# Attention stacks built on chip from two half-precision parts in two partition halves, with plain reduces for the row maxima

### What is the reference?

```python
def _L0_xattn_ref(x, ext_mem, W_attn, b_attn, W_proj, b_proj):
    qkv = x @ W_attn + b_attn
    q, k, v = jnp.split(qkv, 3, axis=2)
    q, k, v = (to_heads(q), to_heads(k), to_heads(v))
    mem_k = to_heads(ext_mem)
    k = jnp.concatenate([mem_k, k], axis=2)
    v = jnp.concatenate([mem_k, v], axis=2)
    att = jnp.einsum('bhtd,bhsd->bhts', q, k) * (1.0 / np.sqrt(HEAD_DIM))
    att = jnp.where(full_mask[None, None], att, -jnp.inf)
    att = jax.nn.softmax(att, axis=-1)
    y = jnp.einsum('bhts,bhsd->bhtd', att, v)
    return y.transpose(0, 2, 1, 3).reshape(B, T, C) @ W_proj + b_proj
...
x = x + _L0_xattn_ref(_layernorm(x, axis=-1), ctx_1024, ...)
x = x + _L0_ffn_ref(_layernorm(x, axis=-1), ...)   # x@ternary(W_fc), gelu, layernorm, @ternary(W_proj)
```

### What does the change do?

Queries and keys are scaled by powers of two and split into two fp16 parts instead of three bf16 parts; a head's stack has 48 rows (three part products) and, for the scores, two rows more for the negated maximum. Two heads stand one above the other, in partitions 0 to 63 and 64 to 127. The stacks of all heads and the values stay in on-chip memory and are placed there by DMAs from the parts: nothing of them goes to HBM and there is one copy, not two. The power of two is found from bounds on the weights at the start. The causal mask of the maxima's tiles is added in PSUM by two small matmuls per tile, and VectorE's masked maximum becomes a plain `tensor_reduce` of the bank; short tiles of two heads share a bank, so a group has 48 tiles, not 56. The unit of work is half a group (4 heads x 512 queries), the longer half first, and a static estimate (`DUE`) sets where the maxima's tiles stand between score steps. All loops are unrolled. Normalisation of the tokens, and the ternary weights, move from VectorE to GpSimd. The projection and normalisation of the first chunk, which stood inside the last group's slot, stand behind the attention.

```diff
-PAIRS = [(0, 0), (0, 1), (0, 2), (1, 0), (1, 1), (2, 0)]
-KR = len(PAIRS) * HD
-KM = KR + 3
+ROWS = 3 * HD
+ROWM = ROWS + 2
+HALF = 64
+Q_PARTS, K_PARTS = (0, 0, 1), (1, 0, 0)
+CORDER = (1, 0)
+HALVES = [(g, c) for g in range(NG) for c in CORDER]
...
+def units_of(c):
+    out = []
+    for i in range(c * TT, (c + 1) * TT):
+        n = MEM + P * (i + 1)
+        plain, rest = n - P, n
+        if n <= CH // 2:
+            parts = [([(0, 0, n), (1, 0, n)], 0, n - P)]
+        elif n <= CH:
+            parts = [([(p, 0, n)], 0, n - P) for p in range(2)]
...
+        else:
+            parts = [([(p, 0, CH)], 0, None) for p in range(2)]
+            parts += [([(p, CH, plain - CH)], 1, None) for p in range(2)]
+            parts += [([(p, plain, P) for p in range(2)], 2, 0)]
+        out += [(i, e, *u) for u in parts for e in range(2)]
+    return out
...
+        qs = [sb(f"qs{b}", [P, CB, PR, CH], F16) for b in range(B)]
+        ks = [sb(f"ks{b}", [P, PR, SP], F16) for b in range(B)]
+        vs = [sb(f"vs{b}", [P, KB, NH, 2 * HD]) for b in range(B)]
...
+            def stack_chunk(n):
+                b, c = n // CB, n % CB
+                for m in (0, 2, 1, 3):
+                    sp.wait_ge(lo_done, 2 * KD * n + m + 1)
+                    for r in range(3):
+                        for e in range(2):
+                            rows = slice(HALF * e + HD * r, HALF * e + HD * (r + 1))
+                            pairs = slice(4 * (m % KD), 4 * (m % KD) + 4)
...
+                            sp.dma_start(dst, parts[m][e:P:2, part, :]).then_inc(qk_st[m], 16)
...
+                    sp.dma_start(qs[g // GB][HALF * e + ROWS:HALF * e + ROWM, c, 2 * (g % GB):2 * (g % GB) + 2, :],
+                                 mrows[c][4 * TT * e:4 * TT * (e + 1), :]).then_inc(mr_ld[c], 16)
...
-                    dve.tensor_tensor_reduce(junk[local % MXB][:, 0:w], MX[local % MXB][:, 0:w], window[:, start:start + w],
-                                             1.0, LOWEST, ALU.add, ALU.max, mpart[c][:, h, ti, slot_:slot_ + 1])\
-                        .then_inc(mx_read, 1)
+                dve.tensor_reduce(mpart[c][:, e, first:first + len(segs), i % TT, slot],
+                                  MX[k % MXB][:, 0:len(segs) * w].rearrange("p (a s) -> p a s", s=w),
+                                  AX.X, ALU.max).then_inc(mx_read, 1)
...
-                pe.matmul(MX[local % MXB][:, 0:w], stq_m[par][0:KR, h, qi * P:(qi + 1) * P],
-                          stk_m[par][0:KR, h, key:key + w], start=True, stop=True).then_inc(mx_full, 1)
+                i, e, segs, slot, diag = u
+                rows = slice(HALF * e, HALF * e + ROWS)
+                for a, (p, key, w) in enumerate(segs):
+                    pair = 2 * (g % GB) + p
+                    ins = pe.matmul(bank[:, a * w:(a + 1) * w], qs[g // GB][rows, c, pair, i % TT * P:(i % TT + 1) * P],
+                                    ks[g // GB][rows, pair, key:key + w], start=(a == 0),
+                                    stop=(diag is None and a == len(segs) - 1), skip_group_check=True)
+                if diag is not None:
+                    cols = bank[:, 0:len(segs) * w].rearrange("p (a s) -> p a s", s=w)
+                    mrow = slice(HALF * e, HALF * (e + 1))
+                    pe.matmul(cols[:, :, diag:diag + P], ma[0][mrow, :], mb[0][mrow, 0:len(segs), :], start=False,
+                              stop=False, skip_group_check=True)
+                    ins = pe.matmul(cols[:, :, diag + HALF:diag + P], ma[1][mrow, :], mb[1][mrow, 0:len(segs), :],
+                                    start=False, stop=True, skip_group_check=True)
+                ins.then_inc(mx_full, 1)
...
+            def scores(n, p):
+                hf, j, col, tok, w = STEPS[n]
+                g, c = HALVES[hf]
+                rows = P if j < KB - 1 else LAST
+                if n == FIRST[hf] and p == 0:
+                    pe.wait_ge(mr_ld[c], 32 * (hf // 2 + 1))
+                if n > 0:
+                    pe.wait_ge(pr_ready[p], n)
+                pair = 2 * (g % GB) + p
+                for e in range(2):
+                    part = slice(HALF * e, HALF * e + ROWM)
+                    ins = pe.matmul(SC[p][0:rows, e, 0:w], ks[g // GB][part, pair, j * P:j * P + rows],
+                                    qs[g // GB][part, c, pair, col:col + w], start=True, stop=True)
+                ins.then_inc(sc_full[p], 1)
...
+            for n in range(NS):
...
+                for p in range(2):
+                    while done < DUE[n][p]:
...
+                        max_item(done)
+                        done += 1
+                    scores(n, p)
+                if n >= LAG:
+                    pv(n - LAG)
...
+            project(0)
+            turn_norm(0)
             hidden(0)
-            pe.wait_ge(y_ready[1], PRIME + NG)
-            with pe.Fori(1, NC) as n:
+            for n in range(1, NC):
                 project(n)
```

More of the change, by code:

```diff
@@ L46 @@
 NG = B * GB
+PR = NH // 2
 S = MEM + T
@@ L96, with selected @@
[L96 to L99, removed]
-MXB = 3
[L103 to L123, removed]
+def selected(n):
+    return sum(d is not None for d in DIAG[:n + 1])
@@ new lines @@
+UNITS = [units_of(c) for c in range(CB)]
+SLOTS = 3
+MXB = 3
+ROWS_LAG = 4
+ITEMS = []
+for _hf, (_g, _c) in enumerate(HALVES):
+    for _n, _u in enumerate(UNITS[_c]):
+        ITEMS.append((_hf, _u))
+        if _hf > 0 and _n == ROWS_LAG - 1:
+            ITEMS.append((_hf - 1, None))
+ITEMS.append((NHF - 1, None))
+NI = len(ITEMS)
+ROWS_ITEM = [ITEMS.index((hf, None)) for hf in range(NHF)]
+LAST_UNIT = [max(k for k, it in enumerate(ITEMS) if it[0] == hf and it[1]) for hf in range(NHF)]
+_at, _item_at, _half_at = 0.0, [], {}
@@ new lines @@
+for _k, (_hf, _u) in enumerate(ITEMS):
+    _item_at.append(_at)
+    _at += 0.3 if _u is None else 0.17 + sum(w for _, _, w in _u[2]) / 960.0
+    _half_at[_hf] = _at
+DUE, _at, STEP_AT = [], 0.0, []
+for _n, _st in enumerate(STEPS):
+    if _n in FIRST:
+        _at = max(_at, _half_at[_st[0]] + 3.5)
+    STEP_AT.append(_at)
+    _due = []
+    for _p in range(2):
+        _due.append(sum(a < _at + 1.0 for a in _item_at))
+        _at += 0.2 + _st[4] * 2 / 1200.0
+    DUE.append(_due)
+for _hf in range(NHF):
+    DUE[FIRST[_hf]][0] = max(DUE[FIRST[_hf]][0], ROWS_ITEM[_hf] + 1)
@@ L124, with bank_before @@
+for _n in range(1, NS):
+    DUE[_n][0] = max(DUE[_n][0], DUE[_n - 1][1])
+    DUE[_n][1] = max(DUE[_n][1], DUE[_n][0])
+SPLIT_AT = [min(n for n in range(NS) if DUE[n][1] > LAST_UNIT[hf] + 1) if hf and DUE[NS - 1][1] > LAST_UNIT[hf] + 1
+            else 0 for hf in range(NHF)]
 PB = 4
 LAG = 2
+QKB = [2, 3, 4, 5] * 2 + [2, 3] * 4
+VVB = [6, 7] * 4 + [6] * 8
+def bank_before(banks, k):
+    return max((x for x in range(k) if banks[x] == banks[k]), default=None)
 def build(nc, x, ctx_in, w_attn, b_attn, w_proj, b_proj, w_fc, ln_w, ln_b, w_out, out):
-    q_scr = nc.dram_tensor("q_scr", [NG, HG, HD, 3, T], BF16).ap()
@@ new lines, in build @@
+        yraw = room(free_q, 0, (KD, CH))
+        ynT = room(free_q, KD * CH, (KD, CH))
+        rwide = room(free_q, 2 * KD * CH, (KD, CH))
+        xb = room(free_q, 3 * KD * CH, (TT, D))
+        x2 = room(free_k, 0, (TT, D))
+        x2c = room(free_k, TT * D, (TT, D))
+        o_t = room(free_k, 2 * TT * D, (TT, D))
+        hi = room(free_k, 3 * TT * D, (KD, CH), F16)
+        lo = room(free_k, 3 * TT * D + KD * CH // 2, (KD, CH), F16)
+        gel = [free_v[:, j * CH:(j + 1) * CH] for j in range(HJ)]
@@ L243, in build @@
         sq = probs
-        halves = [sb(f"halves{i}", [P, CH]) for i in range(2)]
-        ssq = sb("ssq", [P, CH])
+        halves = [free_t[:, i * CH:(i + 1) * CH] for i in range(2)]
+        ssq = free_t[:, 2 * CH:3 * CH]
+        t1 = room(free_t, 3 * CH, (2, D))
         moments = [sb(f"moments{i}", [P, 2, 2]) for i in range(2)]
@@ L529, in store @@
                     sp.dma_start(out_ch[n][:, tiles, :], o_t[:, tiles, :]).then_inc(o_st, 16)
-            with sp.Fori(2, NC) as n:
+            for n in range(2, NC):
                 load_chunk(n)
@@ L635, in _ @@
-            with pool.Fori(0, NG // 2 - 1) as i:
-                slot(i, 0)
-                slot(i, 1)
-            slot(NG // 2 - 1, 0)
-            slot(NG // 2 - 1, 1, last=True)
-            pool.wait_ge(cc_read, 2)
+                pool.tensor_tensor(rs[0][:, :], ve[0][:, :], nhalf[:, :], ALU.pow).then_inc(rs3, 1)
+            for n, (hf, j, col, tok, w) in enumerate(STEPS):
+                for later in range(1, NHF):
+                    if SPLIT_AT[later] == n:
+                        split_max(later)
+                if DIAG[n] is None:
+                    continue
+                a, dw = DIAG[n]
+                rows = P if j < KB - 1 else LAST
+                for p in range(2):
+                    pool.wait_ge(pr_ready[p], n + 1)
+                    part = probs[n % PB][0:rows, 2 * p:2 * p + 2, a:a + dw]
```

(115 more changed lines are left out.)

1037 lines of the change are left out of this document (450 added, 587 removed).

### What did one profiled run look like?

One profiled execution on the slowest core, in us unless ns is written; L12 is line 12 of the kernel. 1 busy time (PEld: TensorE's weight loads), 2 busy tenths in 40 slices (PEclk: granted clock), 3 DMA queues, 4 the chain that ended last, 5 costly groups with the idle time before them and its releaser, 6 DMA issues.

```text
span 517.4 us, 9943 instructions
## 1 busy us (share of the span) xinstructions
PE 455.9 (88%) x2550; PEld 219.2 (42%) x2550; DVE 373.2 (72%) x1207; ACT 243.1 (47%) x335; POOL 151.0 (29%) x275
## 2 busy tenths in 40 slices
PE   2977787989999899999799898998899899898985
PEld 1444443533333233333333332332233676666655
DVE  4468778987989779899589897797033948668362
ACT  2512126235667557676366665565767114050130
POOL 4142433013132121231131321211344417273240
PEclk9989898878999979999789999699799899899898
DMA  7477999929929849489199297017440403100001
GB/s 266 134 240 247 115 294 198 182 47 178 143 71 161 126 126 134 93 157 129 57 179 140 85 154 125 10 35 184 114 154 27 120 27 112 52 20 0 20 20 41
DMA packets 52868, 60.98 MB, mean 118 GB/s; under 512 B 6837, under 2 KB 38111, under 8 KB 51935
## 3 DMA queue, kind: packets, MB, share of 16 engines
q1 hardware_dynamic: 52830, 60.59, 56.2%
HBM read 29.86 MB, written 17.66 MB: 92 GB/s over the span
## 4 chain that ended last, share of the span: by engine, by line
PE 45%; DMA 19%; issue 11%; DVE 7%; SPq 7%; POOL 6%; ACT 4%; DVEq 0%; POOLq 0%; ACTq 0%
DMA m_scr<-mrows 13%; PE ps L1136 12%; PE ps L1202 10%; PE ps L1186 9%; PE ps L1263 6%; DMA stq_e<-m_scr 3%; PE ps L1252 3%; SPq L416 2%; PE ps L1072 2%; DMA k_scr<-probs 2%; SPq L417 2%; POOL stk_m L605 2%; DVE junk L902 2%; ACT probs L762 1%; POOL probs L651 1%
## 5 line engine op out<-in xcount | busy, mean ns | idle before, releaser
L902 DVE CUSTOM_DVE_ANT_0 junk<-ps,window 128x512 bf16<-128x512 f32 (+3 forms) x448 | 225.4, 545 | 40.3 <-PE ps L1136 35.6
L762 ACT ACTIVATE probs<-ps 128x1024 f32<-128x1024 f32 (+4 forms) x224 | 168.6, 792 | 90.3 <-PE ps L1202 89.0
L1136 PE MATMUL ps<-stk_m,stq_m 96*128 96x512 bf16 (+3 forms) x448 | 151.2, 349 | 17.9 <-DMA stq_e<-m_scr 9.4
L1202 PE MATMUL ps<-stq_e,stk_e 99*128 99x512 bf16 (+4 forms) x448 | 129.1, 348 | 4.6 <-DMA stq_e<-m_scr 2.0
L626 POOL TENSOR_SCALAR_AFFINE_SELECT probs<-probs 128x256 f32<-128x256 f32 (+3 forms) x160 | 58.2, 367 | 225.0 <-ACT probs L762 222.7
L1186 PE MATMUL ps<-probs,vst 128*32 128x512 f32 (+5 forms) x896 | 94.5, 507 | 0.0
L1136 PEld LDWEIGHTS ps<-stk_m,stq_m 96*128 96x128 bf16 x448 | 45.0, 101 | 111.3 <-DVE mpart L902 75.2
L1202 PEld LDWEIGHTS ps<-stq_e,stk_e 99*128 99x128 bf16 x448 | 43.3, 105 | 40.9 <-ACT probs L762 11.8
L1263 PE MATMUL ps<-w,stk_e 128*128 128x257 f32 x128 | 33.7, 409 | 4.1 <-DVE t L1016 3.1
L902 DVE DVE_READ_ACCUMULATOR2_ANT mpart<- 128x1 f32 x448 | 37.0, 83 | 0.0
L1072 PE MATMUL ps<-xnT,wqkv 128*128 128x512 f32 x64 | 33.0, 676 | 3.9 <-ACT xnT L694 3.9
(11 more groups left out here) (108 smaller groups left out, 390.9 us busy)
## 6 DMA issues: line engine op xcount, KB each, us to landing
stk_m<-k_scr SPq DMA_DIRECT2D x48, 137.6 KB, 8.8
stk_e<-stk_m SPq DMA_DIRECT2D x8, 825.8 KB, 10.2
stq_m<-q_scr SPq DMA_DIRECT2D x48, 128.0 KB, 9.0
stq_e<-stq_m SPq DMA_DIRECT2D x8, 768.0 KB, 5.8
x_a<-in_x SPq DMA_DIRECT2D x8, 512.0 KB, 5.2
v_scr<-vtile SPq DMA_DIRECT2D x16, 256.0 KB, 4.2
vst<-v_scr SPq DMA_DIRECT2D x8, 512.0 KB
y_scr<-ystage SPq DMA_DIRECT2D x16, 256.0 KB, 3.6
```

The source lines that it names most:

```text
L762: act.activation(probs[(NS * u + s) % PB][0:rows, 2 * k:2 * k + 2, 0:w], SC[k][0:rows, :, 0:w], ACT.Exp, scale=HD ** -0.5).then_inc(pr_rea ...
L902: dve.tensor_tensor_reduce(junk[local % MXB][:, 0:w], MX[local % MXB][:, 0:w], window[:, start:start + w], 1.0, LOWEST, ALU.add, ALU.max, ...
L1136: pe.matmul(MX[local % MXB][:, 0:w], stq_m[par][0:KR, h, qi * P:(qi + 1) * P], stk_m[par][0:KR, h, key:key + w], start=True, stop=True).th ...
L1202: ins = pe.matmul(SC[k][0:rows, h % 2, 0:w], stk_e[u][0:KM, h, j * P:j * P + rows], stq_e[u][0:KM, h, tok:tok + w], start=True, stop=True)
```

### How long did it take before?

| | before |
|---|---|
| time, median of 3 runs (lowest to highest) | 512.13 us (509.68 to 520.27) |
| span of the profiled execution | 517.4 us |
| TensorE matmul busy | 455.9 us (88%) |
| VectorE busy | 373.2 us (72%) |
| ScalarE busy | 243.1 us (47%) |
| GpSimd busy | 151.0 us (29%) |
| VectorE, max of a tile with mask (line 902), 448 tiles | 225.4 us, and 37.0 us reading the accumulator |
| ScalarE, exponentials (line 762), 224 | 168.6 us |
| TensorE, tiles for maxima / scores / times values (lines 1136, 1202, 1186) | 151.2 / 129.1 / 94.5 us |
| DMA moved, packets | 60.98 MB, 52868 |

### What was expected?

The prediction took VectorE and TensorE together to bound the attention before, and needed TensorE below 30 us a group after. It summed 512.1 - 54 (attention) - 10 (start) + 14 (end) - 7 (unrolling) = 455 us, range 428 to 490.

### Faster or slower?

New time over old: 1.303, so slower.

The changed kernel takes 669.22 us (median of 4 runs, 663.95 to 670.09), the kernel before 513.91 us in the same comparison: a ratio of 1.303, 95% interval 1.292 to 1.313. It is slower by 30%, where 455 us (428 to 490) was forecast.

What follows compares the result with a forecast made beforehand.

Steps and rivals of the forecast that it cites:

- three terms: Parts of the forecast sum: attention 54 us less, start 10 us earlier, end 14 us more with perhaps 7 us given back.
- 261 us, 54 less: First tile for maxima to last product: 244 us for eight groups, 5 of last chunk, 12 behind the last half's maxima.
- 10 us earlier: Start: no stack stores and loads, but a scale to find, GpSimd normalising and many small DMAs; 10 us saved, an estimate.
- 30.5 us, 244 us for eight: Attention: VectorE's 27.1 us of reduces a group, with small operations and some of today's idle time, makes 30.5 us.
- the way to a slower kernel: Attention: partition halves run in turn, mask matmuls add 4 us to 34 us a group; about 525 us; slower 0.06.
- This needs TensorE to fall below 30 us a group: Attention: condition of the forecast, that scores of the two partition halves run side by side, like the products' four column strips.
- 34 us for the kernel before: TensorE's attention work a group: 10.2 wide steps of 1.14 us maxima tiles, 1.14 us scores and 1.06 us products.
- some 0.4 us of queue for each of many small DMAs: Start: queue cost of each small DMA, named as a cost against the saving there.
- 14 us more; unrolling gives back perhaps 7 us: End: first chunk's projection and normalisation leave the last slot, adding 14 us; unrolling returns perhaps 7 us.

### Why was the prediction wrong?

**The main cause.** Most of the slowdown was not in the work that was changed, but in what stood around it. Of 151 us, 79 lie before the first scores and 61.5 in the attention (from the first scores to the last product). The largest single cause that a run isolated is TensorE's wait for the copy that empties the one bank of sums: the change had moved it one step or more later in ScalarE's order, and with it put one step earlier the kernel took 612.2 us, not 669.2, and the attention 290.6, not 344.5, against 283.0 before. Second is the start: reordering the DMA issues gave 25 us (644.6 us), and leaving out three quarters of the fold of the layer norm's weight and bias a further 9 to 13. Third is TensorE's clock: with 64 rows read in place of 48 and 50 the kernel took 651 us, 18 less.

**Against the sum of the forecast.** It had three terms. From the first tile for maxima to the last product it put 261 us, 54 less than before; measured were 423.3 (110.8 to 534.1 us), 108 more. It put the start 10 us earlier; the first tile came 32 us later. It put 7 us more behind the attention, and 10.2 were measured. So of the 207 us by which these terms were short, 162 lie in the first and 42 in the start.

**"30.5 us, 244 us for eight": VectorE sets the pace.** The price of VectorE's work was right: 26.6 us a group were measured for the reduces and 27.1 forecast. The step that failed is that VectorE would therefore set the pace. TensorE did, at 43 us a group (344.5/8), with VectorE busy 194 of the 344.5 us. One part is the wait for the bank: 31.4 us in 15 waits, 54 us of the attention with what it drew behind it, where the kernel before had waited 0.4 us. The forecast took the sum of each engine's work and did not follow the one bank that all the products go to. It named no such wait, neither in the sum nor as the way to a slower kernel, and it allowed VectorE 3.4 us a group beside the reduces without a reason why its idle time would not grow: it was 19 us a group ((344.5 - 194)/8). With the copy put back a step the attention still took 36 us a group, TensorE busy for 90% of it and VectorE for 67%.

**"This needs TensorE to fall below 30 us a group": the two partition halves side by side.** TensorE was busy 286 us of the attention, about 36 us a group. The forecast's 34 us for the kernel before added 1.14 us for four tiles and 1.14 us for four scores, from a row that shows scores alone; taken in turn in one step at the full clock the eight took 1.92 us (193.69 to 195.61 us). TensorE was busy 33.3 us a group there, so the total came near by luck. Yet in the changed kernel the halves did run side by side. A full tile for maxima and two full scores took 0.60 us in the kernel after, at full clock:

```profile
247.26 0.39 PE L1057 MATMUL ps<-ks,qs 48*128 48x512 f16 x1
247.26 0.60 PE L1100 MATMUL ps<-qs,ks 50*128 50x512 f16 x2
247.79 1.06 PE L1116 MATMUL ps<-probs,vs 128*32 128x512 f32 x8
```

The tile and the first score start in the same instant; in the kernel before such a pair started 0.22 us apart (230.13 and 230.35 us), and the three together took 0.82 us. What the forecast left out is the clock at which this runs: 0.72 in the attention in place of 0.92. The runs with more rows show one reason: the same matmuls, with nearly the same standstills at the boundaries (31.7 and 28.3 us for 31.4), were granted 0.78 with 64 rows and 0.95 with all 128, where each tile is the sum of two heads and they run one after the other. The standstills are another: with the copy one step earlier and 48 and 50 rows the clock was 0.80. The saving of the halves and the lower clock cancelled: 344.5 us with side by side and 0.72, 345.5 us with neither.

Of the clock the Trainium skill, in TensorE: Matmul & The Clock Gate, Part 1: The HAM clock gate, says that a block gates it by how busy TensorE has recently been. By its rule a TensorE without gaps returns to the full clock. This trace does not bear that out for the stretch from 236 to 244 us, in which TensorE had no gap and stayed at 0.50.

**"10 us earlier": the start.** The first tile for maxima came 32 us later and the first scores 79 us later. The forecast named the queue, "some 0.4 us of queue for each of many small DMAs", and never multiplied. A stack piece took 0.63 us and a piece of the values about 0.8; 96 stack pieces, 32 of the values and 24 of the context are roughly 60 + 26 + 15 = 101 us in one queue. Nor did it ask what stands behind them: the next chunk's tokens, and the values whose buffer the next chunk needs. With the queue reordered the scores started at 163.2 us in place of 189.6. The second thing missed is what the new program puts directly ahead of the first scores, the fold's 32 fp32 matmuls: 27.8 us at a clock of 0.50. The kernel before had them between 90.7 and 108.6 us, at a median of 0.38 us each, and TensorE waited another 1.15 us for the maxima's rows behind them. With all 128 rows read in the tiles between them they took 17.8 us; leaving 24 of them out brought the first scores forward by 15.3 us. Normalising the last chunk ahead of the ternary weights on GpSimd did not bring them forward.

With the issues reordered, the key stacks issued from a second queue and three quarters of the fold left out, the first scores came at 146.3 us: 43 of the 79 us. The other 36 stay open, 16 ahead of the first tile for maxima and 20 between it and the first scores. The trace holds longer chains there (scales that must be found first, values that land 19 us after their issue), but none was taken away in a run.

**The end: "14 us more; unrolling gives back perhaps 7 us".** Measured were 10.2 us more in all. This part was right in kind and near in size.

**The way to a slower kernel that the forecast named, one half after the other and the mask's matmuls, 525 us.** That is not what happened. With the halves one after the other the kernel took 657 us, no more than the 669 with them side by side. The mask's 384 small matmuls were not left out in any run, so what they cost is not shown; in the kernel after they hold 3.3% of the chain of waits in the attention, 11 us, where the forecast had 4 us a group.

### What carries over to other kernels?

A change that makes the bounding engine lighter also changes the order in which the others get their work: look for single buffers (here one bank of sums) that one engine must empty before another goes on, check at which step the emptying stands before and after the change, and put it ahead of work that can wait. Count DMA issues times their time in the queue, and look at what is queued behind them, before counting their bytes: this change halved the bytes and lost time. A contraction cut to fewer rows of TensorE can be paid for in its clock: two halves side by side gained nothing here over one after the other.

### What did the runs show of the hardware?

- TensorE at 1.2 GHz while busy without a gap: 8.00 of 8 us busy at a granted clock of 0.50, with operands of 48 and 50 rows mixed with products of 128 rows. With 48 and 50 rows the attention's clock was 0.72, with 64 rows 0.78, with 128 rows 0.95; with 48 and 50 rows and the wait for the bank gone it was 0.80.
- The plain reduce of a full PSUM bank kept VectorE busy 0.644 us a tile, as long as the masked maximum before (0.644 us); the latter's accumulator read (0.083 us) was all that the plain form saved.
- Two compares and a subtraction over 2048 columns took GpSimd 5.4, 5.4 and 4.1 us. VectorE had taken 1.28 and 2.35 us for the same weights in two instructions.
- An issue of a small DMA held SyncE's or ScalarE's queue for 0.6 us. With the key stacks issued by ScalarE and the rest by SyncE, the first scores came at 161.6 us against 163.2, and ScalarE's issues stood for 15 us in the chain of waits, ahead of its own work.
